# A three-row bf16 product added to every score tile, so that exp's own sum is the softmax denominator

### What is the reference?

```python
q = tokens
k = tokens
tokens = jnp.concatenate([q, k, tokens], axis=1)            # three equal copies, 784 tokens each
...
h = jnp.concatenate([h, _L0_txt_ref(x_txt, tables)], axis=1)  # 77 text tokens behind them
...
gate = jax.nn.sigmoid(to_heads(x @ W_gate.T + b_gate))
scores = jnp.einsum('bhid,bhjd->bhij', q, k) * D ** (-0.5)
attn = jax.nn.softmax(scores, axis=-1)
out = jnp.einsum('bhij,bhid->bhjd', attn, v) * gate         # the sum is over the queries i
return x + out @ W_final.T + b_final
```

### What does the change do?

Every piece of a score product is left open (`stop=False`), and a second product adds to it: a weight of three rows of ones, and three bf16 rows that are 0 in image columns and together -ln 3 in text columns. Text entries of exp are thereby a third of what they were, so that exp's own row sum is a third of the denominator. The text-column sum and the combination on VectorE go. The value weights become 1 and 1/3, and the output projection is multiplied by 1 for image rows and by 3 for text rows where the residual is added. New constants are made on GpSimd ahead of the first iteration; five text buffers move into `e_flat`.

```diff
             def scores(body, b, s, h):
...
                 for a, z in pieces(NU + 1):
-                    ins = pe.matmul(j.tile[0:P, a:z], qs[g][:, h, t * P:(t + 1) * P], ks[g][:, h, a:z],
-                                    start=True, stop=True)
+                    pe.matmul(j.tile[0:P, a:z], qs[g][:, h, t * P:(t + 1) * P], ks[g][:, h, a:z], start=True, stop=False)
+                    z = min(z, NU)
+                    ins = pe.matmul(j.tile[0:P, a:z], ones3[:, :], minus_log3[:, a:z], start=False, stop=True)
                 j.fill(ins)
...
-            def text_sums(body, b, s):
+            def reciprocals(body, b, s):
...
-                chain(dve.tensor_reduce(out=s_txt[:, s % 2, :], in_=e[:, s % 2, :, :, PI:P], axis=AX.XY, op=ALU.add))
-
-            def denominators(s):
-
-                r = s % 2
-                chain.sync()
-                chain(dve.scalar_tensor_tensor(out=den[:, r, :], in0=s_all[:, r, :], scalar=1.5, in1=s_txt[:, r, :],
-                                               op0=ALU.mult, op1=ALU.subtract))
-
-            def reciprocals(s):
-                chain.sync()
-                chain(dve.reciprocal(rden[:, s % 2, :], den[:, s % 2, :]))
+                chain(dve.reciprocal(rden[:, s % 2, :], s_all[:, s % 2, :]))
...
-                j.drain(dve.tensor_tensor(h2[:, :, :], j.tile[0:P, 0:T * D].rearrange("p (t d) -> p t d", t=T),
-                                          h_all[:, b, :, :], ALU.add))
+                j.drain(dve.scalar_tensor_tensor(out=h2[:, :, :], in0=j.tile[0:P, 0:T * D].rearrange("p (t d) -> p t d", t=T),
+                                                 scalar=out_weight[0:P, :], in1=h_all[:, b, :, :],
+                                                 op0=ALU.mult, op1=ALU.add))
...
                             if h == 0:
-                                text_sums(body, b, last)
-                                denominators(last)
+                                reciprocals(body, b, last)
                             if h == 1:
-                                reciprocals(last)
                                 scale_values(last)
...
+                step(pool.memset(out_weight[:, :], 1.0))
+                step(pool.memset(ones3[:, :], 1.0))
+                step(pool.memset(minus_log3[:, :], 0.0))
+                step(pool.memset(log3_texts, LOG3_PARTS[0]))
...
+            def weightings():
+
+                for n in (1, 2):
+                    step(pool.affine_select(out=log3_texts, in_=log3_texts, compare_op=ALU.not_equal,
+                                             fill=LOG3_PARTS[n], base=-n, pattern=[[0, T], [0, PT]], channel_multiplier=1))
+                pool.affine_select(out=out_weight[:, :], in_=out_weight[:, :], compare_op=ALU.is_gt, fill=3.0,
+                                   base=PI, pattern=[[0, 1]], channel_multiplier=-1).then_inc(weighting_ready, 1)
```

More of the change, by code:

```diff
@@ L48 @@
 PRIME = 31
+LOG3_PARTS = (-1.1015625, 0.0029449462890625, 5.27501106262207e-06)
 SEL = int(0.5 * SEQ) - 1
@@ L132, in build @@
         copies = sb("copies", [128, 1], BF16)
+        out_weight = sb("out_weight", [128, 1])
+        ones3 = sb("ones3", [3, P], BF16)
+        minus_log3 = sb("minus_log3", [3, NU], BF16)
+        log3_texts = minus_log3[:, :].rearrange("p (t q) -> p t q", t=T)[:, :, PI:P]
         zeros7 = sb("zeros7", [128, T])
@@ L154, in build @@
         tok_raw = sb("tok_raw", [B, L], I32)
[L155 to L159, removed]
         table_start = sb("table_start", [L, NS, B])
@@ L204, in build @@
         hashes = e_flat[0:B, 3600:3600 + NG * LC].bitcast(I32).rearrange("p (n l) -> p n l", n=NG)
+        tokf, ok, ok2, safe, good_run = (e_flat[0:B, 5200 + n * L:5200 + (n + 1) * L] for n in range(5))
         negmax = sb("negmax", [P, 2, HQ])
         s_all = sb("s_all", [P, 2, HQ])
-        s_txt = sb("s_txt", [P, 2, HQ])
-        den = sb("den", [P, 2, HQ])
         rden = sb("rden", [P, 2, HQ])
@@ L248, in build @@
         patch_weights_in = sem("patch_weights_in")
+        weighting_ready = sem("weighting_ready")
         token_weights_scaled = sem("token_weights_scaled")
@@ L545, in late_consts @@
                 step(pool.memset(images[:, :], 1.0))
-                step(pool.memset(v_weight[:, :], 1.5))
+                step(pool.memset(v_weight[:, :], 1.0))
                 step(pool.memset(copies[:, :], 3.0))
+                step(pool.memset(out_weight[:, :], 1.0))
+                step(pool.memset(ones3[:, :], 1.0))
+                step(pool.memset(minus_log3[:, :], 0.0))
+                step(pool.memset(log3_texts, LOG3_PARTS[0]))
                 step(pool.memset(zeros7[:, :], 0.0))
@@ L552, in late_consts @@
                                          base=PI, pattern=[[0, P]], channel_multiplier=-1))
-                step(pool.affine_select(out=v_weight[:, :], in_=v_weight[:, :], compare_op=ALU.is_gt, fill=0.5,
+                step(pool.affine_select(out=v_weight[:, :], in_=v_weight[:, :], compare_op=ALU.is_gt, fill=1.0 / 3.0,
                                          base=PI, pattern=[[0, 1]], channel_multiplier=-1))
@@ L702, in prologue @@
                 late_consts()
+                weightings()
                 first_rstd("y", PI)
@@ L1450, in epilogue @@
             def epilogue(body, b):
-                text_sums(body, b, STEPS - 1)
-                denominators(STEPS - 1)
-                reciprocals(STEPS - 1)
+                reciprocals(body, b, STEPS - 1)
                 scale_values(STEPS - 1)
@@ L1695, in prologue @@
                 embed("prologue", ("A2", "A3"), 0)
+                pe.wait_ge(weighting_ready, 1)
             def iteration(body, b, nxt, prev):
```

### What did one profiled run look like?

One profiled execution on the slowest core, in us unless ns is written; L12 is line 12 of the kernel. 1 busy time (PEld: TensorE's weight loads), 2 busy tenths in 40 slices (PEclk: granted clock), 3 DMA queues, 4 the chain that ended last, 5 costly groups with the idle time before them and its releaser, 6 DMA issues.

```text
span 1140.5 us, 16405 instructions
## 1 busy us (share of the span) xinstructions
PE 910.4 (80%) x4824; PEld 504.0 (44%) x4824; DVE 825.9 (72%) x1842; ACT 689.9 (60%) x1272; POOL 528.1 (46%) x535
## 2 busy tenths in 40 slices
PE   3578688888888888889788888888797897888764
PEld 3354344435544444545354454435453454444242
DVE  6317778787787967886777977787868967867724
ACT  3347687657665784656756685657757685655510
POOL 4555442850487307860277507851287507230230
PEclk9999899879898896878988798879879898968755
DMA  2144223311352024310253023421353023500000
GB/s 51 28 100 120 63 71 84 98 33 33 80 129 63 0 62 104 94 44 12 69 129 93 0 62 81 107 54 25 75 123 81 0 62 83 131 22 1 23 1 22
DMA packets 65079, 71.66 MB, mean 63 GB/s; under 512 B 44075, under 2 KB 48664, under 8 KB 65048
## 3 DMA queue, kind: packets, MB, share of 16 engines
q1 hardware_dynamic: 58340, 67.05, 24.1%
q0 software_dynamic: 4896, 3.05, 1.7%
q10 hardware_dynamic: 1812, 1.18, 0.5%
HBM read 9.65 MB, written 4.97 MB: 13 GB/s over the span
## 4 chain that ended last, share of the span: by engine, by line
PE 44%; DVE 29%; issue 13%; ACT 9%; POOL 4%; ACTq 1%; DMA 1%; DVEq 0%; POOLq 0%
DVE negmax L1098 16%; PE o_acc L1614 14%; PE slot L1601 9%; PE slot L1498 9%; PE slot L1491 5%; ACT e_flat L893 4%; PE slot L1485 3%; PE slot L1649 2%; DVE s_txt L1109 2%; DVE hi_q L1165 1%; POOL rows_flat L573 1%; DVE tied L1182 1%; ACT pn_flat L828 1%; PE slot L1588 1%; ACT v L880 1%
## 5 line engine op out<-in xcount | busy, mean ns | idle before, releaser
L893 ACT ACTIVATE e_flat<-slot,negmax 123x861 f32<-123x861 f32 x448 | 437.6, 978 | 310.1 <-DVE negmax L1098 306.4
L1098 DVE TENSOR_REDUCE negmax<-slot 123x1 f32<-123x861 f32 x448 | 465.6, 1048 | 184.2 <-PE slot L1601 171.1
L1601 PE MATMUL slot<-ks,qs 128*123 128x512 f32 (+1 forms) x896 | 317.4, 451 | 80.8 <-ACT e_flat L893 74.9
L1601 PEld LDWEIGHTS slot<-ks,qs 128*123 128x123 f32 x896 | 156.3, 210 | 234.6 <-ACT e_flat L893 133.1
L1614 PE MATMUL o_acc<-e_flat,vs 123*32 123x349 f32 (+1 forms) x1792 | 236.3, 655 | 6.4 <-DVE vs L1125 5.8
L573 POOL DMA_INDIRECT rows_flat<-in_L_txt_tables,ids_now x153 | 152.3, 996 | 59.8 <-issue 47.8
L679 POOL PARTITION_ALL_REDUCE edge<-edge x8 | 3.0, 378 | 267.8 <-issue 267.8
L1614 PEld LDWEIGHTS o_acc<-e_flat,vs 123*32 123x32 f32 x1792 | 54.0, 126 | 143.6 <-issue 131.7
L893 ACT ACTIVATION_READ_ACCUMULATOR e_flat<-slot,negmax 123x1 f32 x448 | 87.2, 195 | 0.0
L1491 PE MATMUL slot<-nT,wqkv 65*128 65x349 f32 (+1 forms) x128 | 60.2, 599 | 11.3 <-ACT e_flat L893 9.4
L1109 DVE TENSOR_REDUCE s_txt<-e_flat 123x4 f32<-123x308 f32 x112 | 52.1, 465 | 3.5 <-ACT e_flat L893 3.4
(11 more groups left out here) (227 smaller groups left out, 1321.8 us busy)
## 6 DMA issues: line engine op xcount, KB each, us to landing
qs<-hi_q SPq DMA_DIRECT2D x128, 107.6 KB
qs<-lo_q SPq DMA_DIRECT2D x128, 107.6 KB
ks<-hi_k SPq DMA_DIRECT2D x124, 107.6 KB
ks<-lo_k SPq DMA_DIRECT2D x124, 107.6 KB
patches<-in_x SPq DMA_DIRECT2D x114, 49.0 KB
out<-o_c SPq DMA_DIRECT2D x16, 196.0 KB
rows_flat<-in_L_txt_tables,ids_now POOLq DMA_INDIRECT x153
out<-o_c SPq DMA_DIRECT2D x8, 215.2 KB
```

The lines of the kernel that those rows point to most:

```text
L893: j.drain(act.activation(e[:, s % 2, h, :, :], j.tile[0:P, 0:NU].rearrange("p (t q) -> p t q", t=T), ACT.Exp, bias=negmax[:, s % 2, h:h + ...
L1098: dve.tensor_reduce(out=negmax[:, s % 2, h:h + 1], in_=j.tile[0:P, 0:NU], axis=AX.X, op=ALU.max, negate=True).then_inc(negmax_ready, 1)
L1601: ins = pe.matmul(j.tile[0:P, a:z], qs[g][:, h, t * P:(t + 1) * P], ks[g][:, h, a:z], start=True, stop=True)
```

### What were the times without the change?

| | before |
|---|---|
| time of 3 runs, us | 1129.89, 1141.16, 1148.9 |
| median, us | 1141.16 |
| profiled execution: time / span, us | 1141.98 / 1140.5 |
| TensorE matmul busy, us | 910.4 (80%) |
| VectorE busy, us | 825.9 (72%) |
| ScalarE busy, us | 689.9 (60%) |
| GpSimd busy, us | 528.1 (46%) |
| mean granted clock of TensorE | 0.851 |

### What was predicted before the run?

TensorE and VectorE were taken to share the limit. 1141 + 110 (added product) - 30 (removed VectorE work) - 40 (higher clock) = 1181, plus a few us for new constants: 1185 us, between 1135 and 1245.

### Faster or slower?

Slower: a run takes 57.8% more time than it did.

The change makes the kernel far slower: 1795.65 us (median of 4 runs, 1791.66 to 1799.58) against 1142.29 us (1129.89 to 1148.9), a ratio of 1.578 with a 95% interval of 1.564 to 1.591.

The account below looks back on a forecast made before the run.

Parts of the forecast that it names:

- The limit, and what goes: TensorE (busy 910 of 1140.5 us) and VectorE (826) share the limit; removing VectorE's text sums and denominators saves some 30 us.
- The added product's own time: Three-row product streams columns at the score product's pace, whatever its rows: 0.36 us a head at full clock, 0.71 at half.
- The net price of the product at full height: About 210 us of added TensorE work puts about 110 us on the path; a higher clock gives back about 40.
- The 40 us: Time given back on TensorE's 910 us by a clock rising from 0.85 to about 0.90, put at some 5%.
- The clock: Fuller TensorE stretches leave fewer idle gaps, so its clock rises from 0.85 to about 0.90, giving back about 40 us.
- The chain's share as a scale for the path: With scores 9% of the chain and TensorE idle 230 us, about 110 of 210 us added work reaches the path.

### Why was the prediction wrong?

The main cause of the measured outcome is the height of the added product, 3 of the array's 128 rows. With zero rows added up to 128, and the same columns, matmuls and weight loads, the kernel took 1140.39 us instead of 1795.65. The prediction was 1185 us (1135 to 1245). It had the direction right and the size wrong by a factor of 15 (653 us slower instead of 44). Two of its steps failed on the same assumption, that the number of rows does not matter: what the added product costs by itself, and what it does to the clock.

- **The limit, and what goes: right.** It was forecast that TensorE and VectorE share the limit and that the removed VectorE work, 90 us busy, is worth about 30 us. Without the added product the kernel took 1110.95 us against 1143.98: 33 us.
- **The added product's own time: failed.** The prediction took it "to stream its columns at the pace of the score product, whatever its number of rows": 0.36 us a head at full clock, 0.71 at half. Between matmuls of 128 rows the next weights are loaded under the running matmul (the load began 0.10 us after it); between a matmul of 3 rows and one of 128 the load started only with its own matmul. The medians of a head, when another head followed: 0.49 us at full clock and 0.87 at half before the change, 1.42 and 2.39 with the three-row product. So the product added 0.93 and 1.5 us a head instead of 0.36 and 0.71. (The 0.71 was low for the score product itself, too, which took 0.87.) With 128 rows a head took 0.76 us at full clock, 0.86 where a projection followed (0.49 before in either case), so 0.27 to 0.37 more: at that height the 0.36 us was about right. The trace before held exposed loads of a related kind, between scores and attention products: the load for the attention products at 441.52 us starts with its own matmul, after 0.52 us without a load. There the weights go from 123 columns to 32, so it is not shown to be the same effect.
- **The net price of the product at full height: too high.** The sum had 110 us more on the path for the product and 40 back from the clock, 70 net. With the product left out the kernel took 1110.95 us, with a product of 128 rows 1140.39, so 29 net. This does not explain the miss, as it errs the other way. The 40 us are a small slip as well: 5% of 910 us are 46.
- **The clock: wrong in sign.** It was forecast that fuller stretches leave fewer gaps and lift the clock from 0.85 to 0.90. With 128 and 97 rows that is what came, 0.912 and 0.928. With three rows the clock fell to 0.612 although TensorE was busy 96% of the span. With 32 rows and the same spacing of the matmuls it was 0.696, and the kernel took 1652.53 us. So gaps are not the only thing that lowers the clock: at equal spacing fewer rows lower it too, and then the score, attention and projection products run at half rate as well. How the rest of the fall (0.696 with 32 rows against 0.928 with 97) divides between the rows and the exposed loads stays open. With the three-row product cut to the 77 text columns, loads still exposed, the clock was 0.730. The Trainium skill, "TensorE: Matmul & The Clock Gate", Part 1, says that the throttled state is the default and that "activity releases the throttle", the gate being set by how busy TensorE has been. Our traces agree for the gaps before the change. After it they agree only if busy is not read as the profile's busy share.
- **The chain's share as a scale for the path: wrong here.** The chain of waits had the scores at 9% before, and the prediction put half of the added work on the path. TensorE's spare time was 230 us; with 809 us of further busy time only 77 us of it were left, and TensorE became 92% of the chain, so that nearly all of the added time counts.

How the 655 us divide can be estimated from three runs. The kernels with 3 and with 32 rows have the same spacing and differ in the clock: 402 us at full and 1394 at half against 647 and 1004 (span times the clock's distance from 1, twice). If a microsecond at half clock does k of one at full, 402 + 1394k = 647 + 1004k, k = 0.63, and either would take about 1280 us at full clock throughout. The 128-row kernel, with 201 us at half, comes to 939 + 201 x 0.63 = 1065. By this estimate the exposed loads cost about 215 us and the lower clock about 440. With the clocks of the other three executions of the three-row kernel (0.622 to 0.627) it comes to about 175 and 480; by the heads alone, 448 x (1.42 - 0.87), the loads would be 246 us. The 128-row kernel isn't bound by TensorE alone, so k fits it less well. The larger part is the clock either way.

On the loads, the same page of the Trainium skill, Part 3, says in its findings from traces that a weight load overlaps with a matmul in flight only when their row groups differ; its paragraph on the mechanism also lets a load run ahead into the background weight buffer. The traces differ from the first statement taken alone: loads for 128 rows ran under matmuls of 128 rows (0.10 us after their start), and loads for 3 rows under matmuls of 3 rows (0.05 us). Loads between 3 and 128 rows did not. Here the measurement decides.

### What carries over to other kernels?

Before adding a matmul with few contraction rows between large ones, count it as an exposed weight load on both sides and as a risk to TensorE's clock for everything around it (shown here for 3 and 32 rows between matmuls of 128). Where it must have few rows, put several of them together: with the two score pieces first and the two three-row pieces behind them the kernel took 1507.1 us instead of 1795.65. Better, pad it: in this kernel padding it with zero rows to 97 or 128 turned 1796 us into 1143 and 1140. Read the granted clock beside TensorE's busy share: 96% busy at a clock of 0.61 is not an engine at full rate, and a clock far below that of the same work elsewhere asks what the matmuls look like, not only where the gaps are. And price a new product by start-to-start distances in a stretch that alternates as the new code will, as a product's columns said 0.36 us here and the neighbours made it 0.93.

### What did the runs show of the hardware that was not expected?

- The granted clock fell behind a stretch in which TensorE was busy 5.77 of 6 us, and rose again after attention products of 123 rows.
- Rows of zeros bring the clock back: the 125 further rows of the moving tile hold nothing but zeros, and the mean clock went from 0.612 to 0.912.
- Between products of 128 and 3 or 32 rows each of the four weight loads of a head starts only with its own matmul (1.42 us a head at full clock in both); between 128 and 97 or 128 rows they begin under the matmul before (median 0.87 us a head in both). Loads of 65 rows go with the latter, and so does a load of 3 rows behind a matmul of 3 rows.
- A full-height product over 861 columns in all 448 score tiles costs 29 us of 1111 (1140.39 against 1110.95), while the clock is 0.912 with it and 0.862 without. A three-row product over 77 columns costs 318 (1428.68).
